# Slot scores from raw slots, a value weight folded into its output weight, new order lists, and eight constant products at the start

### Which function is being tuned?

```python
x = x + L0_attn(layernorm(x))
x = x + slots(layernorm(x), ctx)        # touched
x = x + L0_moe(layernorm(x))            # gate product touched
x = x + L1_attn(layernorm(x))           # touched
x = x + L1_xattn(layernorm(x), ctx)
x = x + L1_ffn(layernorm(x))

# slots: P is the context (77 x 128)
Pn = rmsnorm(P, input_norm_w)
k_proj = Pn @ Wk.T; v_proj = Pn @ Wv.T
for _ in range(3):
    sn = rmsnorm(slots, slot_norm_w)
    scores = (sn @ Wq.T) @ k_proj.T * SCALE
    attn = softmax(scores, axis=slots)
    attn = attn / (attn.sum(over context) + EPS)
    slots = gru_cell(attn @ v_proj, slots, ...)

# L1_attn: 8 query heads of 128, one shared key and value head, causal
q = x @ Wq + bq + pe; k = x @ Wk + bk + pe; v = x @ Wv + bv
out = concat_heads(softmax(q @ k.T * scale + causal) @ v) @ Wo
```

### Which lines change?

- Slot scores: the product with kq takes the raw transposed slots (hT), and its result (128 slots x 77) is scaled by the slots' reciprocal norm on ScalarE as it leaves PSUM, then transposed. The copies sn (normed slots) and snT and the transpose between them go. The slots' transpose for the squares is issued with the product.
- Second attention: Wv times Wo of each head is multiplied once on the chip, in chain 0's stage C context part, and split in high and low parts; the folded weight is applied to the tokens by mm3 in place of v, so V's projection and its copy out of PSUM go. The bias becomes a row added to the residual on GpSimd.
- The experts' gate uses float32 products with an unsplit weight; the causal mask is kept once and broadcast; the split of V's weight and the gate's go.
- TensorE runs IDLE_PRODUCTS = 8 float32 products of 384 columns of a tile set to 1.0 before it waits for the first load.
- All four order lists are new (left out here).

```diff
+IDLE_PRODUCTS = 8
...
+            ch.s_qk = ch.snT.rearrange("p b t -> p (b t)")[:, 0:GM].rearrange("p (b m) -> p b m", b=GB)
...
+        wos, wvT = stage[1][:, 1024:1152], stage[1][:, 1152:1280]
+        bvo, pes = stage[2][:, 1024:1152], stage[2][:, 1152:1280]
...
-                 (wq1_h[:], wq1_l[:], wq1, 1.0), (wkv1_h[:, 0:128], wkv1_l[:, 0:128], wkv1[:, 0:128], D ** -0.5),
-                 (wkv1_h[:, 128:256], wkv1_l[:, 128:256], wkv1[:, 128:256], 1.0), (mgate_h[:], mgate_l[:], mgate, 1.0))
+                 (wq1_h[:], wq1_l[:], wq1, 1.0), (wk1_h[:], wk1_l[:], wkv1[:, 0:128], D ** -0.5))
...
+            pe.wait_ge(idle_tile_set, 1)
+            for _ in range(IDLE_PRODUCTS):
+                mm(fused_psum[:, 0, 0:384], wvi[:, 0:128], wvi[:], start=True, stop=True)
...
                     if t == 0:
 
+                        pe.wait_ge(*A["kq_r"].at(1))
+                        pe.wait_ge(*A["xnT_r"].at(3))
                         pe.wait_ge(*C["vbd_r"].at(len(VT)))
+                        if ch is chains[0]:
+                            pe.wait_ge(wvo_lo, 2)
+                    else:
+                        pe.wait_ge(*S["h_r"].at(u))
+                    for b in range(GB):
+                        last = mm(ch.PS[:, 1, b * MC:b * MC + MC], ch.hT[:, b * T:b * T + T], ch.kq[:, b, :], start=True, stop=True)
+                    last.then_inc(S["qk_ps"].sem, 1)
+                    if t > 0:
+                        for b in range(GB):
+                            last = tp(ch.PS[:, 0, b * T:b * T + T], ch.hT[:, b * T:b * T + T], ident)
+                        last.then_inc(S["hp_ps"].sem, 1)
+                    yield
                     pe.wait_ge(*S["sn_r"].at(u + 1))
                     for b in range(GB):
-                        last = tp(ch.PS[:, 1, b * T:b * T + T], ch.sn[:, b, :], ident)
-                    last.then_inc(S["snT_ps"].sem, 1)
-                    yield
-                    if t == 0:
-                        pe.wait_ge(*A["kq_r"].at(1))
-                    pe.wait_ge(*S["snT_r"].at(u + 1))
-                    for b in range(GB):
-                        last = mm(ch.PS[0:MC, 0, b * T:b * T + T], ch.kq[:, b, :], ch.snT[:, b, :], start=True, stop=True)
+                        last = tp(ch.PS[0:MC, 0, b * T:b * T + T], ch.s_qk[:, b, :], ident)
                     last.then_inc(S["sc_ps"].sem, 1)
...
-                    yield
-                    pe.wait_ge(*S["h_r"].at(u + 1))
-                    for b in range(GB):
-                        last = tp(ch.PS[:, 0, b * T:b * T + T], ch.hT[:, b * T:b * T + T], ident)
-                    last.then_inc(S["hp_ps"].sem, 1)
 
 
                 def thread_s():
                     for t in range(3):
                         yield from s_round(t)
+                    yield
+                    pe.wait_ge(*S["h_r"].at(3))
+                    for b in range(GB):
+                        last = tp(ch.PS[:, 0, b * T:b * T + T], ch.hT[:, b * T:b * T + T], ident)
+                    last.then_inc(S["hp_ps"].sem, 1)
...
-                        last = mm3(ch.PB[:, 1, b * NE:b * NE + NE], (ch.b_xh[:, b, :], ch.b_xl[:, b, :]), (mgate_h[:], mgate_l[:]))
+                        mm(ch.PB[:, 1, b * NE:b * NE + NE], ch.b_xh[:, b, :].bitcast(F32), mgate, start=True, stop=False)
+                        last = mm(ch.PB[:, 1, b * NE:b * NE + NE], ch.b_xl[:, b, :].bitcast(F32), mgate, start=False, stop=True)
...
-                    mm3(ch.PB[:, 0, 0:GT], (wkv1_h[:, 0:128], wkv1_l[:, 0:128]), b_x).then_inc(B["k_ps"].sem, 1)
-                    mm3(ch.PB[:, 1, 0:GT], (wkv1_h[:, 128:256], wkv1_l[:, 128:256]), b_x).then_inc(B["v_ps"].sem, 1)
+                    mm3(ch.PB[:, 1, 0:GT], (wk1_h[:], wk1_l[:]), b_x).then_inc(B["k_ps"].sem, 1)
...
+                                pe.wait_ge(wvo_lo, 2)
                                 pe.wait_ge(*B["q_r"].at(H1 - 1 + f))
                             else:
                                 pe.wait_ge(*B["vw_r"].at(2 * b - 1 + f))
-                            mm(ch.PB[:, f, :], ch.v1T[:, b, :], wo1[:, 4 * f:4 * f + 4, :].rearrange("p h d -> p (h d)"),
-                               start=True, stop=True).then_inc(B["vw_ps"].sem, 1)
+                            mm3(ch.PB[:, f, :], (ch.b_xh[:, b, :], ch.b_xl[:, b, :]),
+                                (wvo_h[:, f, :], wvo_l[:, f, :])).then_inc(B["vw_ps"].sem, 1)
...
+                        tp(ch.PX[:, 0, 0:D], wkv1[:, 128:256], ident)
+                        mm(ch.PX[:, 0, D:2 * D], vcol[:, V_BV1:V_BV1 + 1].to_broadcast([128, 128]), wos, start=True,
+                           stop=True).then_inc(wv_psum, 1)
...
+                    if ch is chains[0]:
+                        for f in range(2):
+                            yield
+                            if f == 0:
+                                pe.wait_ge(wv_ready, 2)
+                            pe.wait_ge(*C["vbd_r"].at(f + 1))
+                            mm(ch.PX[:, f, :], wvT, wo1[:, 4 * f:4 * f + 4, :].rearrange("p h d -> p (h d)"), start=True,
+                               stop=True).then_inc(wvo_psum, 1)
...
+                    act.wait_ge(*S["qk_ps"].at(u + 1))
                     act.wait_ge(*S["srs_r"].at(u + 1))
-                    if t == 0:
-                        act.wait_ge(*A["xnT_ps"].at(3))
-                    for b in range(GB):
-                        src = ch.sn[:, b, :] if t == 0 else ch.PS[:, 0, b * T:b * T + T]
-                        last = f(ch.sn[:, b, :], src, ACT.Identity, scale=ch.s_rs[:, b:b + 1])
+                    for b in range(GB):
+                        last = f(ch.s_qk[:, b, :], ch.PS[:, 1, b * MC:b * MC + MC], ACT.Identity, scale=ch.s_rs[:, b:b + 1])
                     last.then_inc(S["sn_r"].sem, 1)
-                    yield
-                    act.wait_ge(*S["snT_ps"].at(u + 1))
-                    f(ch.snT[:].rearrange("p b t -> p (b t)"), ch.PS[:, 1, 0:GT], ACT.Copy).then_inc(S["snT_r"].sem, 1)
...
-                    act.wait_ge(*B["v_ps"].at(1))
-                    f(ch.v1T[:].rearrange("p b t -> p (b t)"), ch.PB[:, 1, 0:GT], ACT.Identity,
-                      bias=vcol[:, V_BV1:V_BV1 + 1]).then_inc(B["v_r"].sem, 1)
...
+                    if ch is chains[0]:
+                        for i in range(2):
+                            yield
+                            act.wait_ge(wvo_psum, i + 1)
+                            f(wvo_h[:, i, :], ch.PX[:, i, :], ACT.Copy).then_inc(wvo_hi, 1)
...
+                    pool.wait_ge(wv_ready, 2)
+                    tt(ch.x4[:], ch.x3[:], bvo.unsqueeze(1).to_broadcast([128, GB, D]), ALU.add).then_inc(B["x3b_r"].sem, 1)
...
+            v.memset(wvi[:], 1.0).then_inc(idle_tile_set, 1)
...
-                    v.tensor_tensor(ch.x4[:, b, :], ch.PB[:, f, 0:D], (ch.x4 if f else ch.x3)[:, b, :], ALU.add).then_inc(B["x4_r"].sem, 1)
+                    v.tensor_tensor(ch.x4[:, b, :], ch.PB[:, f, 0:D], ch.x4[:, b, :], ALU.add).then_inc(B["x4_r"].sem, 1)
...
+                        v.tensor_copy(wvT, ch.PX[:, 0, 0:D]).then_inc(wv_ready, 1)
+                        v.tensor_copy(bvo, ch.PX[:, 0, D:2 * D]).then_inc(wv_ready, 1)
...
+                    if ch is chains[0]:
+                        for i in range(2):
+                            yield
+                            dve.wait_ge(wvo_hi, i + 1)
+                            v.tensor_tensor(wvo_l[:, i, :], ch.PX[:, i, :], wvo_h[:, i, :], ALU.subtract).then_inc(wvo_lo, 1)
...
+                        v.tensor_reduce(wos, wo1[:].rearrange("p h d -> p d h"), AX.X, ALU.add).then_inc(lo_made, 1)
...
```

More of the change, by code:

```diff
@@ L60 @@
 SIGNALS = {
-    "tokensT_psum": "A.xnT_ps:3 S.snT_ps:3 B.xnT_ps:2 C.xnT_ps:2",
+    "tokensT_psum": "A.xnT_ps:3 S.qk_ps:3 B.xnT_ps:2 C.xnT_ps:2",
     "scores_psum": f"A.s_ps:{2 * GB} S.sc_ps:3 B.s_ps:{2 * GB} C.s_ps:{GB}",
@@ L65 @@
     "products_psum": f"A.qk_ps:2 A.v_ps:1 A.ob_ps:{GB} A.y_ps:1 A.cnT_ps:1 A.kq_ps:1 A.vw_ps:{GB} "
[L66 removed]
+                     f"C.xk_ps:1 C.xv_ps:1 C.vbd_ps:{len(VT)} S.g_ps:12 B.mg_ps:1 B.up_ps:{NJ} B.dn_ps:{2 * GB} B.k_ps:1 "
                      f"B.q_ps:{H1} B.vw_ps:{2 * GB} C.xq_ps:1 C.xy_ps:1 C.fg_ps:1 C.fb_ps:1 C.ff_ps:{2 * GB}",
@@ L91 @@
     "expert_halves_ready": f"C.zh_r:{GB}",
-    "squares_pool": f"B.sqp_r:{NJ // 2}",
+    "squares_pool_biased_tokens": f"B.sqp_r:{NJ // 2} B.x3b_r:1",
     "probs_scaled_pool": f"B.pn1_r:{GB}",
 }
+IDLE_PRODUCTS = 8
 EARLY = {"c_ident": 128, "vectors": NV, "L0_attn_Wq": 128, "L0_attn_Wk": 128, "L0_attn_Wv": 128, "L0_attn_bv": 128,
@@ L107 @@
     "pe": (
[L108 to L112, removed]
+        "aaabbabaabwabbccaacabddababcaccbadbacaddbcdcbcbaabcabdcddcbbdaacdbdcdcabbdaaadccdacbbbaaddbdcacabaac"
@@ L113 @@
+        "bdbdccacbadcddbdcacdcabdcdaaabcdbdcbabdcccadbdaddcbaacdbaabcbdbbcadcccbaddcbaddacbaaabdcbabdcbcaacca"
+        "aadbacadadaccadcbbdcbbacdbcbcbbcaddacbbdcdadcbdbababbacbdbbcbacaddccbbdcdbdadabcbbaaddbcabadbbadbdba"
```

(63 more changed lines are left out.)

16 lines of the change are left out of this document (7 added, 9 removed).

### What does the profiler show before the change?

One profiled execution on the slowest core, in us unless ns is written; L12 is line 12 of the kernel. 1 busy time (PEld: TensorE's weight loads), 2 busy tenths in 40 slices (PEclk: granted clock), 3 DMA queues, 4 the chain that ended last, 5 costly groups with the idle time before them and its releaser, 6 DMA issues.

```text
span 311.4 us, 5827 instructions; the slowest of 8 cores (307.0 to 311.4 us)
## 1 busy us (share of the span) xinstructions
PE 281.0 (90%) x1938; PEld 220.9 (71%) x1938; DVE 237.9 (76%) x930; ACT 194.4 (62%) x652; POOL 87.4 (28%) x120
## 2 busy tenths in 40 slices
PE   0699998899898988999999999999999998877994
PEld 0465454466896977899999997986799876545441
DVE  3865857867877777999745996975357698999985
ACT  1159998478889897586652115345779583654543
POOL 0455302465211011158342100201113123002344
PEclk9999999799999999999999999999999999999999
DMA  6993000000000000000000000000000000000001
GB/s 130 271 354 113 0 0 2 0 1 4 0 2 0 1 3 0 2 1 2 0 2 0 3 0 3 0 2 0 0 3 0 3 0 2 1 0 2 1 17 51
DMA packets 3941, 7.61 MB, mean 24 GB/s; under 512 B 447, under 2 KB 2555, under 8 KB 3784
## 3 DMA queue, kind: packets, MB, share of 16 engines
q1 hardware_dynamic: 3480, 6.15, 6.5%
q10 hardware_dynamic: 432, 1.10, 1.5%
HBM read 6.72 MB, written 0.52 MB: 23 GB/s over the span
## 4 chain that ended last, share of the span: by engine, by line
PE 66%; DVE 17%; ACT 9%; DMA 3%; issue 2%; POOL 2%; SPq 0%; DVEq 0%
PE PM L627 9%; PE PM L667 5%; PE PM L655 4%; PE PM L589 4%; PE PM L590 4%; PE PM L591 4%; PE PM L687 4%; PE PM L562 4%; DMA m_h<-in_x_dram 3%; PE PM L559 3%; PE PM L822 2%; PE PM L448 2%; ACT b_p L889 2%; PE PM L679 2%; DVE xn L1310 2%
## 5 line engine op out<-in xcount | busy, mean ns | idle before, releaser
L627 PE MATMUL PM<-wdn,m_h 128*128 128x128 f32 x256 | 31.1, 275 | 0.0
L627 PEld LDWEIGHTS PM<-wdn,m_h 128*128 128x128 f32 x256 | 30.0, 192 | 0.5 <-issue 0.5
L1030 ACT ACTIVATE b_p<-PM,b_nm 128x128 f32<-128x128 f32 x64 | 22.7, 379 | 12.2 <-DVE b_nm L1506 12.1
L1004 ACT ACTIVATE m_h<-PM 128x512 f32<-128x512 f32 x32 | 18.9, 597 | 9.6 <-PE PM L591 8.4
L1479 DVE SCALAR_TENSOR_TENSOR xc<-PM,m_w,xc 128x128 f32<-128x128 f32 x56 | 19.1, 346 | 6.0 <-PE PM L627 4.8
L1209 POOL TENSOR_TENSOR m_h<-m_h 128x512 f32<-128x512 f32 x16 | 17.8, 1124 | 16.4 <-ACT m_h L1004 16.4
L562 PEld LDWEIGHTS PM<-m_h 77*128 77x128 f32 x144 | 20.5, 191 | 1.4
L1219 POOL TENSOR_TENSOR b_p<-b_p,b_rs 128x512 f32<-128x512 f32 x8 | 8.3, 1040 | 47.0 <-DVE b_rs L1515 47.0
L562 PE MATMUL PM<-m_h 77*128 77x128 f32 x144 | 21.5, 276 | 0.0
L889 ACT ACTIVATE b_p<-PM,a_nm 128x128 f32<-128x128 f32 x64 | 18.8, 482 | 4.0 <-DVE a_nm L1346 4.0
L1506 DVE TENSOR_REDUCE b_nm<-PM 128x4 f32<-128x512 f32 x16 | 11.0, 689 | 11.1 <-PE PM L667 11.1
(11 more groups left out here) (295 smaller groups left out, 875.3 us busy)
## 6 DMA issues: line engine op xcount, KB each, us to landing
staging<-in_L_ffn_w_up_dram SPq DMA_DIRECT2D x2, 512.0 KB
wdn<-in_L_ffn_w_down_dram SPq DMA_DIRECT2D x1, 1024.0 KB
m_h<-in_x_dram SPq DMA_DIRECT2D x4, 128.0 KB, 9.4
staging<-in_L_attn_Wq_dram SPq DMA_DIRECT2D x1, 512.0 KB
wo<-in_L_attn_Wo_dram SPq DMA_DIRECT2D x1, 512.0 KB
fw<-in_L_ffn_expert_w_dram SPq DMA_DIRECT2D x1, 512.0 KB
out_dram<-xc SPq DMA_DIRECT2D x4, 128.0 KB, 1.7
b_p<-in_fused_dram ACTq DMA_DIRECT2D x1, 448.0 KB, 7.9
```

Of the source, the lines that this page charges most:

```text
L627: last = mm(ch.PB[:, f, (e % 4) * 128:(e % 4) * 128 + 128], ch.m_h[:, 2 * e + k, b * T:b * T + T], wdn[:, 2 * e + k, :], start=(k == 0), s ...
L1004: f(ch.m_hj[:, j, :], ch.PB[:, j % 2, :], ACT.Relu).then_inc(B["relu_r"].sem, 1)
L1030: last = f(ch.b_p[:, j, :], ch.PB[:, h, i * T:i * T + T], ACT.Exp, bias=ch.b_nm[:, j:j + 1], accum_out=ch.b_sum[:, j:j + 1])
```

### What were the times without the change?

| | |
|---|---|
| median of 3 runs | 314.14 us (312.65 to 314.67) |
| span of the profiled execution, slowest core | 311.4 us |
| spans of the 8 cores | 307.0 to 311.4 us |
| TensorE (PE) busy | 281.0 us, 90% |
| weight loads (PEld) busy | 220.9 us, 71% |
| VectorE (DVE) busy | 237.9 us, 76% |
| ScalarE (ACT) busy | 194.4 us, 62% |
| GpSimd (POOL) busy | 87.4 us, 28% |
| chain of work that ended last | PE 66%, DVE 17%, ACT 9%, DMA 3% |

### Did it help?

Change in run time: -4.8%.

The changed kernel takes 299.57 us, the kernel before on the same chip 314.38 us: a ratio of 0.9523, 95% interval 0.9485 to 0.956, so 14.8 us or 4.8% less. The prediction had 308 us with a range of 302.5 to 313. One of the four runs of the changed kernel was disturbed (334.07 us, one die at a lower clock) and is left out of the ratio.

What follows compares the result with a forecast made beforehand. The prediction took TensorE to set the pace in the middle of the kernel (busy 30.87 of 34 us from 90 to 124 us). It summed 3.7 + 1.5 + 1.0 = 6.2 us less, so 308 us, range 302.5 to 313.

Steps and rivals of the forecast that it cites:

- the new lists: The four engines' order lists: the prediction said they can't be costed and gave them no term in the sum.
- TensorE's work taken off: Mainly slot rounds, V projection, folded products and chain 0's context stage: work leaving TensorE, net 3.7 us less.
- The slot score products: 12 slot rounds: products of 77 instead of 128 columns, 0.44 to about 0.27 us each, 2.1 us less.
- The folded products and the V projection: Second attention: V projection gone, 1.4 us; 16 folded products at 0.72 us against 0.86 us, 2.2 us less.
- The context stage: Chain 0, added once: two products of 512 columns, a transpose and a bias product, about 2.0 us more.
- a swap of transposes one for one: Each of the 12 slot rounds: transposes exchanged one for one, so no saving counted for them.
- The shorter path of a slot round: Product beside squares, copy before scores gone: 0.73 us per round, 2.2 us in three, counted 1.5 us as chains hide some.
- The constant products: Kernel start: should end half-speed products, but VectorE and the loads bind there too; 1.0 us less.
- the tail: The part of the kernel after 260 us: no saving counted.
- The rival: Weight folding holds chain 0 through ScalarE and VectorE passes, lists queue other chains behind it: about 318 us; slower given 0.08.

### Why was the prediction wrong?

The prediction said 308 us, 6.2 us less than before; measured were 299.57 us, 14.8 us less. The direction was right, the time lay 2.9 us below the range.

**The step that failed: the new lists were set to nothing** ("can't be costed"), though they carry the largest part. The main cause of the measured gain is the new order of TensorE's work. Take one core of each kernel whose first transposes start at the same time (8.5 us); they end at 310.0 and 294.8 us, 15.2 us apart. The score products of the first attention (stage A) take 10.2 us instead of 14.6, 4.4 us less with the same code, and TensorE's idle time is 11.5 us instead of 16.9, 5.3 us less.

The 4.4 us come from pairs. Two neighbouring score products that read different row halves of the array take 1.07 us together, where two apart take 2.1, and the new list has seven such pairs where the old one has three. With the changed kernel's list altered at a few places so that three pairs were left, the kernel took 306.87 us instead of 299.57 (ratios 0.9713 and 0.9523). Between two cores with the same clock (0.994) that was 4.6 us: the scores ended 4.7 us later and the core 4.6 us later, 300.2 against 295.6 us. With no pair left the kernel took 308.44 us (ratio 0.9844), and a core whose clock stayed up ended 6.1 us later. What is saved in stage A arrives whole at the end, since TensorE has little idle time behind it (1.7 of 80 us from 60 to 140 us). This could have been read from the trace before: two score records at 24.71 us take 1.12 us, and four at 33.78 us take 1.13.

The clock is the second way. In stage A TensorE has gaps, and there its clock falls on some cores. With three pairs left all cores but one went at half the clock for 6.8 to 13.7 us between 34 and 56 us; the slowest, after a stretch busy for only 6.01 of 8.50 us, ended at 305.6 us. In the changed kernel two cores of eight had a fall up to 60 us (3.4 us from 12.2 us on, 3.4 us from 32.4 us on); in the kernel before four had one of 3.4 us between 49 and 62 us. So the falls of the kernel with three pairs left are longer than those of the kernel before, and the 6.0 to 7.3 us that it lost are not the pairs' share of the 14.8 us; the 4.4 us above are nearer.

The pairs alone don't do it: six pairs put into the old list left that kernel at 318.13 us (ratio 1.0102, interval 1.0017 to 1.0186). Its score products took 1.9 us less on one core, and TensorE idled for 2.2 us more. The 5.3 us of idle time I put down to the rest of the lists and to the shorter slot round: with the new operations in the old order TensorE idled for 26.0 us, and that kernel took 330.27 us.

**TensorE's work taken off, 3.7 us net: too large.** Its terms, by distances from start to start on the same two cores:
- The slot score products were to fall from 0.44 to 0.27 us a round, 2.1 us in 12 rounds. They fell from 5.36 to 5.11 us in all, 0.25 us. They did not get cheaper in the ratio of their columns (77 to 128).
- The folded products and the V projection were to save 2.2 + 1.4 = 3.6 us. All products of Q, K, V and the folded weight together fell from 28.9 to 25.6 us, 3.3 us: near enough. Three folded passes take 0.77 us where they follow a float32 product (start 203.67, next start 204.44; 6 of the 16), and 0.70 us where they follow a float32r pass (209.04 to 209.74).
- The context stage grew by 2.6 us, not 2.0; its two products of 512 columns take 1.88 us (the row at 60.98 below).
- The experts' gate was not in the sum. Its change to float32 products cost 1.0 us (gate and up projection 26.4 to 27.5 us).

The slot score products of the kernel before, core 7, then of the changed kernel, core 3 (duration ns min/median/max of a record, first and last start us):

```profile
L533 PE MATMUL PM<-m_h x48: 270/272/334, 70.0 to 118.5; 128*77 128x128 f32 x48
```

```profile
L540 PE MATMUL PM<-m_h x48: 227/275/304, 65.8 to 110.7; 128*128 128x77 f32 x48
```

TensorE's timeline of core 3 of the changed kernel:

```profile
60.98 1.88 PE L780 MATMUL PM<-wo,staging 128*128 128x512 f32 x4
...
203.67 0.48 PE L603 MATMUL PM<-wvo_h,b_xh 128*128 128x512 f32 x1
203.98 0.39 PE L604 MATMUL PM<-wvo_h,b_xl 128*128 128x512 f32 x1
...
204.44 0.28 PE L603 MATMUL PM<-b_xh,wq_h 128*128 128x256 f32 x1
...
209.04 0.40 PE L603 MATMUL PM<-wvo_h,b_xh 128*128 128x512 f32 x1
...
209.74 0.39 PE L603 MATMUL PM<-wvo_h,b_xh 128*128 128x512 f32 x1
```

The forecast terms make 3.3 + 0.25 - 2.6 = 0.95 us net, where 3.7 were forecast, and with the gate nothing is left. The other products of the slot rounds, which the prediction had as a swap of transposes one for one, took 1.0 us less. As arithmetic for TensorE, folding the weights is worth 0.7 us.

**The shorter path of a slot round, 1.5 us: right in kind, too small.** With one copy of 256 columns put back on that path in each round, in lists that were fitted without it, the kernel took 304.52 us and lost 1.5 points (ratio 0.9669 against 0.9523), and a core with its clock up lost 2.4 us. The prediction took 0.73 us per round off three rounds of one chain and let the others hide a third of it, for the copy and the product beside the squares together. But four chains share ScalarE in that stage (busy for 65 of 80 us), and its list is in strict order, so a copy delays the chains behind it too; that last link is argued, not measured by itself.

**The constant products, 1.0 us: nothing.** Without them the changed kernel took 297.95 us (ratio 0.9508, interval 0.9474 to 0.9542, against 0.9485 to 0.956 with them); with them the kernel before took 315.94 us (1.0042). The first products do run at full speed behind them (0.70 us instead of 1.22 for a product of 256 columns in two records), but TensorE then idles longer (10.7 to 12.5 us on the eight cores with them, 9.9 to 11.1 without), and on some cores the clock falls right behind them (0.50 from 12 to 22 us on one core of the kernel before with them added). It was a local price added to the sum without asking what waits last there.

**"For the tail I count nothing": missed by about 2 us.** From the start of the second attention's last product to the end it took 310.0 - 259.1 = 50.9 us and takes 294.8 - 245.8 = 49.0 us, with no operation changed there. In the kernel with new operations and old lists it is again 324.0 - 273.1 = 50.9 us, so this part is the lists'.

**The rival, about 318 us by a hold-up in the context stage,** didn't come with the new lists but did with the old ones: new operations in the old order took 330.27 us, with the context stage ending 11.0 us later. It was a real danger that the new lists removed. The folding's own wait shows there (1.7 us of TensorE behind its VectorE pass), but the clock fell too, so its share of the 11.0 us stays open. So the 14.8 us are not a sum of operations and lists: with these operations the old order lost, and the new order won.

What stays open: from 60 to 140 us TensorE's idle time fell from 5.7 to 1.7 us, and with the copy put back it was 2.8 us, so the greater part of that fall has no test of its own. Open too is whether the old operations could be brought down by lists of their own. Two lists searched with a timing model didn't do it (ratios 1.0116 and 1.0132), but both lost pairs of score products, which took 15.6 to 17.0 us, against 13.9 to 14.6 in the kernel before.

### What carries over to other kernels?

Where engines run fixed lists, compare neighbours in the list before costing operations: here two products on different row halves cost one instead of two when they were adjacent, and a saving on the engine that was busy 98% of the time behind that point arrived whole at the end. A search over lists can trade such neighbours away: it did so here, while its timing model promised 3.5%. Keep gaps out of the early stages, since the slowest of eight cores pays for every fall of the clock. A change of operations and a change of order must be priced together: here the new operations in the old order lost 5% (330.27 us) where both together gained 5%.

### What did the runs show of the hardware?

- Two float32 products with 64 of 128 rows and 512 columns took 1.07 us together when they stood side by side on different row halves (24.67 to 25.74), as long as one alone (24.71 to 25.77).
- The clock fell on some cores and not on others in the same execution of one program: in the changed kernel with three of its seven pairs left it was 0.50 on core 0 from 34.5 to 48 us, while core 2 had this:

```profile
26.00:34.50 8.50, 8.44 (x52) 4.43 (x51) 4.21 (x15) 6.52 (x19) 2.08 (x2) 1.00 0.11 43
34.50:48.00 13.50, 11.08 (x61) 5.28 (x60) 12.00 (x39) 11.08 (x33) 4.39 (x6) 1.00 0.00 0
```

The level 0.50 of a stretch is the lower of the two (1.2 of 2.4 GHz). The Trainium skill, "TensorE: Matmul & The Clock Gate", What's actually happening, says that a monitor sets the clock by how busy the array has been recently. The rows agree: 6.01 of 8.50 us busy ahead of the fall, 8.44 of 8.50 us on the core that kept it.
- A float32r pass of 512 columns behind a float32 product takes 0.31 us from start to start (203.67 to 203.98), the next ones 0.23. In all six places of core 3 where a folded product stands so, the first pass took 0.31 to 0.32 us, and in the other ten 0.23 to 0.24: about 0.08 us, which a list pays or saves by its order.
- A float32 product of 77 columns with a weight of 128 x 128 took 0.213 us, one of 128 columns with a weight of 128 x 77 took 0.223 us (5.11 and 5.36 us for the 24 of the slot rounds).
